# Second attention: the output projection as float16 products, two heads at a time, in the weighted sums' third bank

## What was changed

The projection becomes three float16 products per head (high by high, high by low, low by high) instead of one in float32. ScalarE writes the transposed heads as a high float16 part, VectorE the low part; the product of Wv and Wo is split in the same way when the weights are prepared (ScalarE copies it twice, GpSimd subtracts). Y0 and Y1 are gone. In the odd half TensorE does two heads (six products) at the end of each of chunks 3 to 10, into columns of the weighted sums' third bank that the sums leave free, and VectorE adds the whole to the residual once a pair, as it copies the sums out two chunks into the next half. The loop is now a first pair, one pair, two turns of six, one pair and a last. One semaphore serves all VectorE chains instead of one per stage.

```diff
             g.wait_ge(gathered, 16 * 2 * IC)
             for m in range(HEADS):
-                g.wait_ge(qk_copied, 2 * m + 2)
-                g.tensor_tensor(k.qk_lo[:, :, m, :], k.qk_full[m % 2][:, :, :], k.qk_hi[:, :, m, :], ALU.subtract
+                g.wait_ge(qk_copied, 3 * m + 3)
+                g.tensor_tensor(k.qk_lo[:, :, m, :], k.product_up[m % 2][:, 0:D].rearrange("p (c n) -> p c n", n=DC),
+                                k.qk_hi[:, :, m, :], ALU.subtract).then_inc(qk_split, 1)
+                g.tensor_tensor(k.vo_lo[:, m, :], k.product_up[m % 2][:, D:2 * D], k.vo_hi[:, m, :], ALU.subtract
                                 ).then_inc(qk_split, 1)
...
                 a.activation(k.qk_hi[:, :, m, :], qk, ACT.Identity, scale=QK_UP).then_inc(qk_copied, 1)
-                a.activation(k.qk_full[m % 2][:, :, :], qk, ACT.Identity, scale=QK_UP).then_inc(qk_copied, 1)
-                a.activation(k.vo_w[:, m, :], product(m)[:, D:2 * D], ACT.Identity).then_inc(w_read, 2)
+                a.activation(k.vo_hi[:, m, :], product(m)[:, D:2 * D], ACT.Identity, scale=QK_UP).then_inc(qk_copied, 1)
+                a.activation(k.product_up[m % 2][:, :], product(m), ACT.Identity, scale=QK_UP).then_inc(qk_copied, 1)
+                a.wait_ge(qk_copied, 3 * m + 3).then_inc(w_read, 2)
...
-SLOTS1 = {0: ([], []), 1: (["T"], []), 2: ([], []), 3: ([], ["Y0", "M0"]), 4: ([], ["Y1", "M1"]),
+SLOTS1 = {0: ([], []), 1: (["T"], []), 2: ([], []), 3: ([], ["M0"]), 4: ([], ["M1"]),
...
+PROJECT = range(3, 11)
+HEADS_EACH = HEADS // len(PROJECT)
+TURNS1, UNROLL1 = 2, 6
...
+def pair_loop1(eng, body):
+    body("first", 0)
+    body("mid", 1)
+    with eng.Fori(0, TURNS1) as turn:
+        for n in range(UNROLL1):
+            body("mid", turn * UNROLL1 + (2 + n))
+    for pair in range(2 + TURNS1 * UNROLL1, PAIRS - 1):
+        body("mid", pair)
+    body("last", PAIRS - 1)
...
+    def projection():
+        return k.bank(O + 2, (0, TT), D, BANK - D)
...
-                else:
-                    first = HEADS // 2 * int(name[1])
-                    for h in range(first, first + HEADS // 2):
-                        last = pe.matmul(k.bank(SHARED, (0, TT), D), k.heads_t[:, h, :, :], k.vo_w[:, h, :],
-                                         start=(h == first), stop=(h == first + HEADS // 2 - 1))
                 last.then_inc(full, 1)
+
+            def project(first, count, fresh):
+                for h in range(first, first + count):
+                    for n, (heads, vo) in enumerate(((k.heads_hi, k.vo_hi), (k.heads_hi, k.vo_lo), (k.heads_lo, k.vo_hi))):
+                        last = pe.matmul(projection(), heads[:, h, :, :], vo[:, h, :], start=fresh and h == 0 and n == 0,
+                                         stop=(h == HEADS - 1 and n == 2), skip_group_check=True)
+                if first + count == HEADS:
+                    last.then_inc(y_full, 1)
...
+                        if odd and part != "first" and j in PROJECT:
+                            if j == PROJECT[0]:
+                                at_least(pe, free, turns.number(part, pair, (0, "OT")) + 1)
+                            project(HEADS_EACH * PROJECT.index(j), HEADS_EACH, False)
...
-            for name in ("OT", "Y0", "Y1"):
-                unit("epi", PAIRS, 0, name, turns.number("epi", 0, name), BATCH)
+            unit("epi", PAIRS, 0, "OT", turns.number("epi", 0, "OT"), BATCH)
+            pe.wait_ge(o_copied, BATCH)
+            pe.wait_ge(free, turns.number("epi", 0, "OT") + 1)
+            project(0, HEADS, True)
...
-                    last = a.activation(k.heads_t[:, :, 1 - odd, :],
-                                        k.bank(SHARED, (0, P), HQ).rearrange("p (h q) -> p h q", q=SEQ),
-                                        ACT.Identity)
+                    a.activation(k.heads_hi[:, :, 1 - odd, :],
+                                 k.bank(SHARED, (0, P), HQ).rearrange("p (h q) -> p h q", q=SEQ),
+                                 ACT.Identity, scale=QK_UP).then_inc(heads_hi_done, 1)
+                    return
...
+            def add_projection(pair):
+                v.wait_ge(y_full, pair + 1)
+                row = k.resid[:, bass.ds(pair, 1), :].rearrange("p o d -> p (o d)")
+                return v.scalar_tensor_tensor(out=row, in0=projection(), scalar=k.gate_y[0:TT, 0:1],
+                                              in1=row, op0=ALU.mult, op1=ALU.add)
...
-                v.tensor_copy(k.heads_u[:, 6, :], k.bank(O + 2, (0, P), DC + 1)).then_inc(o_copied, 1)
+                last = v.tensor_copy(k.heads_u[:, 6, :], k.bank(O + 2, (0, P), DC + 1))
+                if projected_pair is not None:
+                    last = add_projection(projected_pair)
+                last.then_inc(o_copied, 1)
...
+            def split_heads(batch, par):
+                v.wait_ge(heads_hi_done, batch + 1)
+                v.scalar_tensor_tensor(out=k.heads_lo[:, :, par, :],
+                                       in0=k.bank(SHARED, (0, P), HQ).rearrange("p (h q) -> p h q", q=SEQ),
+                                       scalar=QK_UP, in1=k.heads_hi[:, :, par, :],
+                                       op0=ALU.mult, op1=ALU.subtract).then_inc(free, 1)
...
-                            copy_sums(batch - 1)
+                            copy_sums(batch - 1, pair - 2 if not odd and not (isinstance(pair, int) and pair < 2) else None)
                         subtract(part, batch, odd, j)
-                        for name in each_unit(part, odd, j, ["Y0", "Y1"] + [f"M{m}" for m in range(QT)]):
+                        if j == 0 and part != "first":
+                            split_heads(batch - 2, odd)
+                        for name in each_unit(part, odd, j, [f"M{m}" for m in range(QT)]):
```

More of the change, by code:

```diff
@@ L171, with __init__ @@
 class Chain:
-    def __init__(self, eng, sem):
-        self.eng, self.sem, self.n = eng, sem, 0
+    def __init__(self, eng, k):
+        self.eng, self.k = eng, k
     def mark(self, ins):
-        ins.then_inc(self.sem, 1)
-        self.n += 1
-        return self.n
+        ins.then_inc(self.k.vec, 1)
+        self.k.vec_marks += 1
+        return self.k.vec_marks
     def settle(self):
-        self.eng.wait_ge(self.sem, self.n)
+        self.eng.wait_ge(self.k.vec, self.k.vec_marks)
 class Kit:
@@ L192, in __init__ @@
         self.keep = ExitStack()
+        self.vec, self.vec_marks = self.sem("vec"), 0
     def sem(self, name):
@@ L249, in make_persistent @@
             k.heads_n = k.sbuf(s1, "heads_n", [P, QT, DC])
-            k.heads_t = k.sbuf(s1, "heads_t", [DC, HEADS, 2, SEQ])
+            k.heads_hi, k.heads_lo = (k.sbuf(s1, n, [DC, HEADS, 2, SEQ], F16) for n in ("heads_hi", "heads_lo"))
         with ExitStack() as s0:
@@ L425, in setup @@
     (ld_x, ld_small, ld_w, consts, pool_own, w_ready, pe_small, small_ready, q_full, q_cen, q_log,
-     q_rstd, q_var, q_hat, q_done, vec, gates_rd, stacked, act_own, q_read) = k.sems(
+     q_rstd, q_var, q_hat, q_done, gates_rd, stacked, q_read) = k.sems(
         "ld_x", "ld_small", "ld_w", "consts", "pool_own", "w_ready", "pe_small", "small_ready",
-        "q_full", "q_cen", "q_log", "q_rstd", "q_var", "q_hat", "q_done", "vec", "gates_rd",
-        "stacked", "act_own", "q_read")
+        "q_full", "q_cen", "q_log", "q_rstd", "q_var", "q_hat", "q_done", "gates_rd",
+        "stacked", "q_read")
     GROUP = 4 * TT
@@ L509, in _ @@
         def _(v):
-            chain = Chain(v, vec)
+            chain = Chain(v, k)
             v.wait_ge(ld_w, 16 * (5 + HPAIRS))
@@ L617, in _ @@
                     src = k.bank(n % 2, (0, P), GROUP)
-                    a.activation(k.qtmp[:, buf, :], src, ACT.Identity, bias=k.bias_c[:, h:h + 1]
-                                 ).then_inc(act_own, 1)
+                    a.activation(k.qtmp[:, buf, :], src, ACT.Identity, bias=k.bias_c[:, h:h + 1])
                     a.activation(k.qsq[:, buf, :], src, ACT.Square, bias=k.bias_c[:, h:h + 1]
@@ L1191, in layer1_weights @@
     k.qk_hi, k.qk_lo = (k.sbuf(s, n, [P, DK, HEADS, DC], F16) for n in ("qk_hi", "qk_lo"))
-    k.vo_w = k.sbuf(s, "vo_w", [DC, HEADS, D])
+    k.vo_hi, k.vo_lo = (k.sbuf(s, n, [DC, HEADS, D], F16) for n in ("vo_hi", "vo_lo"))
 def ffn_memory(k, s):
@@ L1235, in ffn_memory @@
         k.wq1_t = k.sbuf(prep, "wq1_t", [HD1, 2, D])
-        k.qk_full = [k.sbuf(prep, f"qk_full{n}", [P, DK, DC]) for n in range(2)]
+        k.product_up = [k.sbuf(prep, f"product_up{n}", [P, DK * DC + D]) for n in range(2)]
         with ExitStack() as tokens:
@@ L1277, in ffn_prepare @@
     norm = k.norm.start_rows()
-    (ld, gathered, consts, own_p, casts, vec, counted, spread, wq_done, turned, turned_read, tok_read,
+    (ld, gathered, consts, own_p, casts, counted, spread, wq_done, turned, turned_read, tok_read,
      x_done, scales, ld_w) = k.sems(*("f0_" + n for n in (
-         "ld", "gathered", "consts", "own_p", "casts", "vec", "counted", "spread", "wq_done",
```

(106 more changed lines are left out.)

## The computation

```python
# B = 32, T_text = 56, D_TEXT = 256, T_vis = 1500, D_VISION = 128, 16 heads of 128, 8 key/value heads
q = (text_hidden @ Wq).reshape(B, T_text, N_HEADS, HEAD_DIM).transpose(0, 2, 1, 3)
k = (vision_tokens @ Wk).reshape(B, T_vis, N_KV_HEADS, HEAD_DIM).transpose(0, 2, 1, 3)
v = (vision_tokens @ Wv).reshape(B, T_vis, N_KV_HEADS, HEAD_DIM).transpose(0, 2, 1, 3)
k = jnp.repeat(k, GROUPS, axis=1)
v = jnp.repeat(v, GROUPS, axis=1)
scores = jnp.einsum('bhtd,bhsd->bhts', q, k) / scale
attn = jax.nn.softmax(jnp.where(mask, scores, -jnp.inf), axis=-1)
attn = jnp.nan_to_num(attn, nan=0.0)
out = jnp.einsum('bhts,bhsd->bhtd', attn, v)
return out.transpose(0, 2, 1, 3).reshape(B, T_text, N_HEADS * HEAD_DIM) @ Wo
...
x = x + jnp.tanh(g_xattn[1]) * _L1_xattn_ref(_layernorm(x, axis=-1), ctx_1024, mask_BxS2_bf1, ...)
```

## Baseline

| | before |
|---|---|
| time, median of 3 runs | 3452.82 us (3452.22 to 3453.23) |
| profiled execution, its time and its span | 3454.71 us, 3453.0 us |
| PE busy, share of the span | 2948.4 us, 85% |
| PEld busy | 2090.5 us, 61% |
| DVE busy | 2307.1 us, 67% |
| ACT busy | 2065.2 us, 60% |
| POOL busy | 1276.2 us, 37% |
| granted TensorE clock, mean | 0.944 |

### One profiled run, no edit

The page is one execution under the profiler, slowest core; times in us unless marked ns, Lnnn a source line. Parts: engine busy times, 40 slices in busy tenths (PEclk is TensorE's granted clock), DMA queues, the critical chain, the costliest instruction groups (busy, mean ns, idle before and its releaser), DMA issues. The chain is left out here.

```text
span 3453.0 us, 87862 instructions
## 1 busy us (share of the span) xinstructions
PE 2948.4 (85%) x34164; PEld 2090.5 (61%) x34164; DVE 2307.1 (67%) x3329; ACT 2065.2 (60%) x2759; POOL 1276.2 (37%) x706
## 2 busy tenths in 40 slices
PE   3599999999999999954388999999989999999666
PEld 1266666666666666632246777777767777777555
DVE  6366766766666667578866777777777777777401
ACT  1377777777777777622335666666666666666211
POOL 6123222222222232132403555555555555555211
PEclk9799999999999999966689999999999999999778
DMA  1333333333333333220023111111111111110233
GB/s 37 78 76 79 79 82 81 75 80 76 82 77 75 76 79 79 57 86 0 11 110 132 48 48 48 48 48 48 48 49 48 48 48 48 48 48 16 72 122 129
DMA packets 138188, 225.72 MB, mean 65 GB/s; under 512 B 22391, under 2 KB 98968, under 8 KB 136505
## 3 DMA queue, kind: packets, MB, share of 16 engines
q1 hardware_dynamic: 135257, 215.00, 21.7%
q0 software_dynamic: 2528, 5.12, 0.5%
HBM read 119.59 MB, written 22.21 MB: 41 GB/s over the span
## 5 line engine op out<-in xcount | busy, mean ns | idle before, releaser
L2233 POOL TENSOR_TENSOR probs_lo<-probs,probs_hi 125x896 f16<-125x896 f32 x384 | 734.1, 1912 | 749.9 <-ACT probs_hi L2067 749.9
L2061 ACT ACTIVATE probs<-shifted,mask_bias 125x896 f32<-125x896 f32 x384 | 400.1, 1042 | 494.1 <-DVE shifted L2108 489.2
L1043 DVE TENSOR_REDUCE maxima<-psum 112x1 f32<-112x496 f32 (+1 forms) x1024 | 510.1, 544 | 170.1 <-PE psum L822 166.5
L1147 POOL TENSOR_TENSOR kc<-kc,krs 128x1536 f32<-128x1536 f32 x64 | 220.3, 3442 | 745.3 <-ACT krs L980 745.3
L1968 PE MATMUL psum<-rows_hi,probs_hi 125*128 125x129 f16 x2688 | 478.0, 221 | 18.1 <-POOL probs_lo L2233 11.3
L2155 DVE CUSTOM_DVE_ANT_0 masked<-psum,bias_row 128x1500 bf16<-128x1500 f32 x224 | 385.3, 1720 | 144.2 <-PE psum L1925 133.8
L1972 PE MATMUL psum<-rows_hi,probs_lo 125*128 125x129 f16 x2688 | 476.6, 221 | 0.0
L1970 PE MATMUL psum<-rows_lo,probs_hi 125*128 125x128 f16 x2688 | 475.9, 220 | 0.0
L2108 DVE TENSOR_TENSOR shifted<-psum,shift 125x896 f32<-125x896 f32 x384 | 417.4, 1087 | 66.3 <-PE psum L1953 66.0
L996 ACT ACTIVATE probs<-psum 124x896 f32<-124x896 f32 x384 | 354.9, 924 | 134.3 <-PE psum L808 134.3
L2067 ACT ACTIVATE probs_hi<-shifted,mask_bias 125x896 f16<-125x896 f32 x384 | 394.3, 1027 | 0.0
(11 more groups left out here) (370 smaller groups left out, 5409.0 us busy)
## 6 DMA issues: line engine op xcount, KB each, us to landing
key_stack<-key_hi SPq DMA_DIRECT2D x512, 96.0 KB
key_stack<-key_lo SPq DMA_DIRECT2D x256, 96.0 KB
rows<-in_ctx_dram SPq DMA_DIRECT2D x32, 750.0 KB
bias_row<-bias_scratch SPq DMA_DIRECT2D x32, 750.0 KB, 4.0
rows_raw<-in_ctx_dram SPq DMA_DIRECT2D x96, 248.0 KB
w<-in_L_ffn_w_dram SPq DMA_DIRECT2D x16, 1024.0 KB, 7.5
q_hi_scratch<-q_stage_hi SPq DMA_DIRECT2D x4, 1792.0 KB, 5.7
q_lo_scratch<-q_stage_lo SPq DMA_DIRECT2D x4, 1792.0 KB, 10.1
```

The costliest lines, as they stand in the source:

```text
L1043: last = v.tensor_reduce(k.maxima[:, m, c:c + 1], k.bank(maxima_bank(m, b), (0, TT), hi - lo, lo), AX.X, ALU.max)
L2061: a.activation(k.probs[j % 2][0:CH1, :, :].rearrange("p h c -> p (h c)"), src, ACT.Exp, bias=bias, scale=SCALE1 / (UP * UP)).then_inc(p_do ...
L2233: g.tensor_tensor(k.probs_lo[j % 3][:, :], k.probs[j % 2][0:CH1, :, :].rearrange("p h c -> p (h c)"), k.probs_hi[j % 3][:, :], ALU.subtrac ...
```

## Forecast, written ahead of the run

TensorE was taken to set the pace in the second attention. Per pair 8.7 - 4.0 - 0.6 - 0.4 = 3.7 us, 56 us over 15 pairs, plus 1 to 2 us in the epilogue: 3395 us, 8 in 10 between 3378 and 3416.

## On the chip

The kernel now needs 2.5% less time.

The changed kernel takes 3366.47 us (median of 4 runs, 3364.5 to 3366.79), against 3452.52 us for the kernel before in the same runs: 0.975 of it, 95% interval 0.9733 to 0.9766, 86 us less. The forecast was 3395 us with 3378 to 3416 us as the range; the change gained half as much again as forecast.

What follows compares the result with a forecast made beforehand.

Steps and rivals of the forecast that it cites:

- What the old projection cost: Second attention, odd half: the float32 projection costs 8.73 us a pair, two runs of about 3.7 us plus waits for VectorE.
- What a float16 product costs: TensorE in the second attention: 0.109 us per float16 matmul of 256 columns, 5.2 us for the 48 put back per pair.
- the forecast's strongest way to a slower kernel: Small products' weight loads not hidden, doubling 0.109 us: projection about 10.5 us a pair, kernel 3477 us; slower given 0.04.
- How much of the stream hides: Eight chunks with products: TensorE's waits for VectorE swallow 0.15 us each, 1.2 us of 5.2 us, leaving 4.0 us.
- The side costs on VectorE: Second attention, VectorE: late release charged 0.3 us per half, 0.6 us a pair; residual addition about 0.4 us a pair.
- a late release of the shared banks: Chunk 0: VectorE's new subtraction, about 1.09 us, mostly fits a 1.44 us gap; 0.3 us per half added.
- the residual addition before the third bank is released: VectorE's residual addition ahead of the third bank's release delays the sums by about 0.4 us a pair.
- The preparation of the weights: Weight products: longer copies and second GpSimd subtraction precede a TensorE wait on VectorE and should be hidden, costing nothing.
- The sum: Whole kernel: 3.7 us saved per pair, 56 us over 15 pairs, and a further 1 to 2 us in the epilogue.

## Review

### Why the forecast had the direction right and the size wrong

**What happened.** The kernel went from 3452.5 to 3366.5 us because the output projection of a pair, which stood as two lumps of float32 products in the banks that all units share, became 48 short float16 products laid into the waits of TensorE. The stretch of a pair that holds the projection fell from 47.70 to 41.70 us, the other half stayed at 39.04 us, and this repeats 14 times, with 5.1 to 6.6 us each. Parted by runs that undid one thing at a time: leaving the shared banks, still float32 and still two lumps (and with one residual addition a pair instead of two), brought it to 45.39 us (2.31 us); spreading the float32 products over eight chunks brought it to 42.96 us (2.43 us); float16 brought it to 41.70 us (1.26 us). In this order the place carried 79% of the gain, the arithmetic 21%. The other order gives the arithmetic a little more: with float16 products in two lumps of the third bank the stretch took 43.72 us, 1.67 us less than with float32, which is 28%. Float16 products in the old banks were not run, so what the arithmetic is worth there is not shown. With float32 products in the new place the whole kernel took 3381.12 us, against 3453.16 us for the kernel before beside it: 72 of the 86 us.

**What the old projection cost: right.** The forecast read 8.73 us a pair off the starts of the score products around it. By the halves it was 47.70 - 39.04 = 8.66 us. The wait behind it was in the trace: after each lump the next unit stood still for 0.8 to 0.9 us, until VectorE had added the lump to the residual and so freed the banks (timeline of PE, kernel before, the unit behind each lump):

```profile
2583.98 0.81 PE L1925 MATMUL psum<-ctx_hi,q_hi 128*128 128x500 f16 x3 [0.90 <-DVE resid L2165]
...
2591.62 0.81 PE L1925 MATMUL psum<-ctx_hi,q_hi 128*128 128x500 f16 x3 [0.83 <-DVE resid L2165]
```

**What a float16 product costs: right.** 0.109 us was forecast from score products of 448 columns at 0.19 us; the trace after has 0.108 us from start to start, so no weight load shows between them. Weight loads that are not hidden were the forecast's strongest way to a slower kernel, and that did not come about. Eight float32 heads took about 3.5 us of stream, 0.43 to 0.44 us each, four times one float16 product, so three float16 products save a quarter of the stream and no more. The Trainium skill, FP8 and Floating Point Precision, TensorE Precision Notes, gives true float32 four passes through the array; the ratio in this trace agrees.

**How much of the stream hides: the main step that failed.** The forecast let 1.2 us of 5.2 us vanish in TensorE's waits, at 0.15 us in each of eight chunks. It was 5.23 - (41.70 - 39.04) = 2.57 us. The forecast took the waits of the middle chunks for those of all. Chunk by chunk, a half without the projection (kernel before; starts of the scores of chunks 4, 10, 11 and of the next chunk 0; those of chunk 5 start at 2544.48):

```profile
2541.03 0.35 PE L1953 MATMUL psum<-q_hi,ctx_hi 128*125 128x448 f16 x1
...
2560.07 0.35 PE L1953 MATMUL psum<-q_hi,ctx_hi 128*125 128x448 f16 x1
...
2563.63 0.40 PE L1953 MATMUL psum<-q_hi,ctx_hi 128*125 128x448 f16 x1 [0.54 <-DVE shifted L2108]
...
2567.35 0.35 PE L1953 MATMUL psum<-q_hi,ctx_hi 128*125 128x448 f16 x1
```

and a half with it (changed kernel, chunks 4, 5, 10, 11 and 0):

```profile
2542.01 0.35 PE L1976 MATMUL psum<-q_hi,ctx_hi 128*125 128x448 f16 x1
...
2545.62 0.35 PE L1976 MATMUL psum<-q_hi,ctx_hi 128*125 128x448 f16 x1
...
2563.72 0.35 PE L1976 MATMUL psum<-q_hi,ctx_hi 128*125 128x448 f16 x1
...
2567.09 0.35 PE L1976 MATMUL psum<-q_hi,ctx_hi 128*125 128x448 f16 x1
...
2570.35 0.35 PE L1976 MATMUL psum<-q_hi,ctx_hi 128*125 128x448 f16 x1
```

Chunk 10 took 3.56 us without its six products and takes 3.37 us with them, so it hides 0.65 + 0.19 = 0.84 us. Chunk 11, which has no products, falls from 3.72 to 3.26 us; a wait of 0.35 us for ScalarE, which stood in it, is gone too. Chunk 4 goes from 3.45 to 3.61 us and hides 0.49 us. These three hide 1.8 us. Chunks 5 to 9 alternate at 3.02 and 3.26 us without products and take 3.62 us each with them, which hides about 0.75 us: there the forecast's 0.15 us a chunk was right. Chunks 10 and 11 are those in which VectorE has the maxima's end, the division of the heads and the split of the rows behind each other, and TensorE waits for it (the 0.54 us above). With the same 48 float16 products in two lumps, in chunks 3 and 4, the half is longer too, but chunks 10 and 11 still take 3.56 and 3.72 us and the wait for VectorE stays (timeline of PE, that kernel, chunks 10, 11 and 0):

```profile
2661.86 0.35 PE L1976 MATMUL psum<-q_hi,ctx_hi 128*125 128x448 f16 x1
...
2665.42 0.40 PE L1976 MATMUL psum<-q_hi,ctx_hi 128*125 128x448 f16 x1 [0.53 <-DVE shifted L2136]
...
2669.14 0.35 PE L1976 MATMUL psum<-q_hi,ctx_hi 128*125 128x448 f16 x1
```

So it is not enough that the half spends longer on TensorE: the lumps hid 0.55 us, the pieces, which go on up to chunk 10, 2.57 us. That VectorE catches up in the chunks just before is a reading of the timelines; no run was made for it alone. With each product done twice, the second 48 cost 4.70 us of their 5.23 us and the hidden part stopped at 3.10 us, about the same as the 3.0 us for a float32 stream of 6.9 us: spread over these eight chunks, the waits are a stock of about 3.1 us, and the 48 products used up most of it.

**The side costs on VectorE: wrong, both were nothing.** The forecast charged 0.6 us a pair for a late release of the shared banks, since the heads are now split by VectorE, and 0.4 us for the residual addition before the third bank is released. The split takes 1.07 us in a gap of 1.44 us, and the half without the projection takes 39.04 us with the split and also in the float32 runs, which have none. The addition does hold TensorE's sums back, by 0.38 us in chunk 2 (2.70 before, 3.08 us after), but chunk 3 then takes 3.01 instead of 3.40 us, and the half stays at 39.04 us: the delay ran into a wait that was there anyway. Hidden stream (1.4 us) and side costs (1.0 us) together are 2.4 us a pair that the forecast had too many.

**The preparation of the weights: wrong, by 5.0 us the other way.** The forecast held the second GpSimd subtraction hidden, because TensorE waits there for VectorE. But VectorE itself became slower. The timeline of VectorE, kernel before:

```profile
1504.09 1.76 DVE L1498 TENSOR_TENSOR wtmp<-wg,up_mask 128x1536 f32<-128x1536 f32 x1
...
1521.48 2.08 DVE L1508 TENSOR_SCALAR wu<-wu,inv_w 128x256 f32<-128x256 f32 x6
...
1538.87 1.62 DVE L1265 TENSOR_TENSOR qd<-wd,wtmp 128x1408 bf16<-128x1408 f32 x1
1540.53 0.48 DVE L1475 TENSOR_SCALAR diag<-ident,amax_w 128x128 f32<-128x128 f32 x2
```

and the changed kernel, with GpSimd's subtractions now running to the end of this stretch:

```profile
1503.66 1.76 DVE L1501 TENSOR_TENSOR wtmp<-wg,up_mask 128x1536 f32<-128x1536 f32 x1
...
1522.02 3.38 DVE L1511 TENSOR_SCALAR wu<-wu,inv_w 128x256 f32<-128x256 f32 x6
...
1543.07 1.97 DVE L1265 TENSOR_TENSOR qd<-wd,wtmp 128x1408 bf16<-128x1408 f32 x1
1545.08 0.48 DVE L1478 TENSOR_SCALAR diag<-ident,amax_w 128x128 f32<-128x128 f32 x2
```

The same operations run longer (2.08 to 3.38 us, 1.62 to 1.97 us), and from the first line to the last it is 41.4 us instead of 36.4 us. In the float32 run with the products spread, which prepares the weights as before, it is 36.45 us again (1501.01 to 1537.46), so the splitting of the second weight product is what costs the 5.0 us. That run takes back ScalarE's longer copies as well as GpSimd's subtractions; that it is GpSimd which slows VectorE is read from the timelines. The Trainium skill, SBUF — State Buffer, Who interferes with whom, says that a VectorE instruction with two SBUF inputs contends with a GpSimd instruction that reads SBUF. This trace agrees with it: GpSimd's subtraction of 128x256 takes 2.18 us beside one of VectorE's two-input operations (`qu`) and 0.67 us a little later beside a reduction with one input (timelines of GpSimd and VectorE, changed kernel):

```profile
1530.37 2.18 POOL L1333 TENSOR_TENSOR vo_lo<-product_up,vo_hi 128x256 f16<-128x256 f32 x1
...
1534.52 0.67 POOL L1333 TENSOR_TENSOR vo_lo<-product_up,vo_hi 128x256 f16<-128x256 f32 x1
```

```profile
1529.92 2.11 DVE L1265 TENSOR_TENSOR qu<-wu,wtmp 128x1536 bf16<-128x1536 f32 x1
...
1534.07 1.62 DVE L1503 TENSOR_REDUCE amax_w<-wtmp 128x2 f32<-128x1408 f32 x1
```

But VectorE's two-input operations make up only 1.0 us of the 5.0 us. Operations with one tensor input, like the scalings that went from 2.08 to 3.38 us, make up the other 4.0 us; the rule just named does not cover them, and no run here shows what slowed them.

**The sum.** Between the first and the last copies of sums, where 15 pairs at 3.7 us, 56 us, were forecast, 89.0 us went: 14 pairs at 6.0 us and 3.9 us in the last make most of it. 2.7 us come from the epilogue and behind it (1 to 2 us forecast); 1.5 us went between the other stages, and 5.0 us are given back in the preparation.

### What to carry to other kernels

Before changing the arithmetic of an operation that stands in a lump on the busiest engine, try moving it: the same float32 products in another bank and in eight pieces brought 72 of the 86 us here. How much a stream can hide is read from the engine's waits chunk by chunk over the whole period, and not from a typical chunk; it depends on where the pieces stand (0.55 us in two lumps, 2.57 us in eight pieces), and it is a stock that runs out. And before calling an addition to a side engine hidden, look at whether it slows the engine that everybody waits for.

### What was not expected of the hardware

Float16 products accumulated into the free columns of a bank into which the weighted sums accumulate in between showed no cost of their own: 0.108 us for 256 columns, as for scores in a bank of their own. And in the preparation of the weights, where GpSimd's subtractions run beside VectorE, operations of the same shape took 1.62 or 1.97 us on VectorE and 0.67 or 2.18 us on GpSimd.
